# Row sums of softmax: two heads folded onto 64 rows each and summed by two f32r products

## The chip, the cores and the metric

The program runs on the 8 cores of one Trainium2 chip, each on its own 4 of the 32 batch entries; the cores exchange nothing. The metric is the device time of the slowest core in microseconds. The profile is of one execution; its rows below are of core 0 unless another core is named.

## The reference, cut to what matters

Cross-attention, then a feed-forward block, each with a residual. The change is in the softmax's denominator alone.

```python
x = x + attention(layernorm(x), ctx)            # x: 32 x 112 x 256, ctx: 32 x 375 x 256, 16 heads of 64
attn = clip(q @ k.T * 64 ** -0.5, -11, 11)      # per head: 112 queries, 375 keys
attn = softmax(attn)                            # the sum over the 375 keys is what is computed anew
out = (attn @ v) @ Wo + bo
x = x + ffn(layernorm(x))                       # five products with ternary weights, silu and two gelu
```

## The kernel before

**Tiling.** Heads go in pairs (two heads of 64 fill 128 rows); a core has 4 entries x 8 pairs = 32 pairs, in 8 groups of `GROUP = 4`. Keys lie on the partitions in three chunks of 128 (128, 128 and 119 used), so a score tile is keys x queries, and the sum over keys is a sum over partitions. f32r operands come as a high and a low part (`_hi` a copy rounded to f32r, `_lo` the difference), and products are made in two or three passes of such parts.

**One group `t`.** TensorE, in `group(t)`: row sums of the group before (`sum_rows(t - 1)`, L691), products with the values of the group before (`pv(t - 1)`, L704), scores of this group (`qk`, L679), three value projections (`project_v`, from group 1 on), key projections for the next group (`project_k`), in group 0 four query projections (`project_q`) behind two key projections, in groups 2, 4, 6 the output projection (`project_o`), in groups 0, 2, 4 the transposes of the next entry's context (L603), in 5 and 6 those of finished rows (L746). All projections share line L595 (`in_three`). ScalarE takes the exponentials (L993), the head of the normed output (L960), the value copies (L950), the key copies (L946), in group 0 a weight head (L1003) and the query copies (L955). VectorE takes the reciprocal of the sums before (L1198), the norm (L1207), the clip of the exponentials (L1180), and for each pair two additions that sum the three key chunks (L1190, L1193), giving `sums`, 128 keys x 2 heads x 112 queries; then the tail of the output (L1212), context statistics and norms. GpSimd has little: constants, the copy of the small vectors (L562), the bias on the residual (L571), two Newton square roots.

**Row sums.** For each pair and head, a product of `ones` (128 x 64) with `sums` (128 x 112, f32) puts the denominators on the 64 rows of that head: 8 f32 products a group, each two records in the trace, in half-width tiles. The last group sums 2 pairs so; its other two pairs (`FINAL`) take their sums straight from the clipped exponentials (L714).

**What sets the order.** Every engine runs its own list in the order written; a wait on a semaphore holds all behind it. PSUM has 8 banks: six for scores, and a ring of two (`RINGS = 2`) that the units K, V, Q, S (sums) and P (value products) take in turn, in the order of `USERS`. A unit opens when the unit two before it in the ring has been emptied: K, V and Q by ScalarE's copy, S by the reciprocal, P by the norm.

```python
RING = [u for u in USERS if u[0] in "KVQSP" and u not in PROLOGUE]
...
    if user in RING:
        return [RING.index(user) % RINGS]
...
                    for b in banks_of(user):
                        before = user_before(user, b)
                        if before is not None:
                            wait_emptied(pe, before, frees(before))
```

## Time and profile before

| | |
|---|---|
| median of 3 timed runs | 232.79 us (232.69 to 233.11) |
| profiled execution: span of its slowest core | 230.3 us (the eight cores: 227.8 to 230.3) |
| median of the runs above that span | 2.5 us |
| TensorE, its weight loads | 222.9 us (97%), 205.4 us (89%) |
| VectorE, ScalarE, GpSimd | 158.4 us (69%), 110.2 us (48%), 10.9 us (5%) |

The span runs from the first to the last instruction of a core; a timed run holds some time around it. Busy shares are averages over stages: a wait is read from the engine's timeline of the group that it lies in. In a timeline a row gives the start and the length of an instruction in us, its engine, line and operands, and in brackets how long its engine had been idle and what ended that.

### The profile page before, as it was taken

What the parts mean: (1) busy time and instruction counts of PE and PEld (TensorE: products, weight loads), DVE (VectorE), ACT (ScalarE), POOL (GpSimd) and SP (SyncE); (2) the same over time, 40 slices, a digit from 0 to 9 for tenths busy, and PEclk for the clock granted to TensorE, in tenths of its full rate; (3) what the DMA queues carried; (4) which work ended last, traced back from release to release, by engine and by line L of the source; (5) the groups of instructions that cost most, each with busy time, mean ns of one, the idle gap of its engine ahead of it and who ended that gap; (6) DMA issues with size and microseconds to landing.
All of it is one profiled execution on the core that took longest, in us unless ns stands there. A gap on an engine that the chain in (4) does not pass through costs nothing.

```text
span 230.3 us, 5482 instructions; the slowest of 8 cores (227.8 to 230.3 us)
## 1 busy us (share of the span) xinstructions
PE 222.9 (97%) x2270; PEld 205.4 (89%) x2270; DVE 158.4 (69%) x359; ACT 110.2 (48%) x197; POOL 10.9 (5%) x46
## 2 busy tenths in 40 slices
PE   7999999999999999999999999999999999999990
PEld 7888899899899898998998997999999989999990
DVE  3999688998907998539978089957999731333242
ACT  2568686643524626487496686129551121212200
POOL 1000600005000050000000000000000000000000
PEclk9999999999999999999999999999999999999998
DMA  6999876766746787766767100999000000000002
GB/s 129 248 352 284 255 158 160 143 144 142 139 108 210 231 230 242 202 212 141 167 141 165 66 3 4 269 276 336 37 0 0 0 3 0 0 0 0 3 21 64
DMA packets 13098, 30.42 MB, mean 132 GB/s; under 512 B 1424, under 2 KB 2960, under 8 KB 12816
## 3 DMA queue, kind: packets, MB, share of 16 engines
q1 hardware_dynamic: 12672, 29.68, 47.9%
q8 instruction: 20, 0.33, 0.6%
q10 hardware_dynamic: 400, 0.36, 0.5%
q14 instruction: 6, 0.05, 0.1%
HBM read 29.58 MB, written 11.99 MB: 181 GB/s over the span
## 4 chain that ended last, share of the span: by engine, by line
PE 91%; DVE 6%; issue 1%; ACT 0%; POOL 0%; POOLq 0%; DVEq 0%; ACTq 0%
PE banks L595 35%; PE banks L802 28%; PE banks L679 9%; PE banks L704 8%; PE banks L868 3%; PE banks L691 3%; PE banks L579 3%; PE banks L603 1%; DVE wkv_lo L1301 1%; DVE x_n L1173 1%; DVE x_stats L1161 1%; PE banks L723 1%; PE banks L714 1%; PE banks L746 0%; DVE ctxT_lo L1155 0%
## 5 line engine op out<-in xcount | busy, mean ns | idle before, releaser
L1098 ACT ACTIVATE full<-banks,smalls 128x448 f32<-128x448 f32 x16 | 9.9, 635 | 39.3 <-PE banks L802 39.3
L993 ACT ACTIVATE probs<-banks 128x672 f32<-128x672 f32 x32 | 20.9, 736 | 14.2 <-PE banks L679 14.1
L1198 DVE RECIPROCAL rden<-banks 128x448 f32<-128x448 f32 (+1 forms) x8 | 22.3, 2782 | 3.2 <-PE banks L691 3.2
L802 PE MATMUL banks<-b_lo,h 128*128 128x448 f32 x64 | 23.4, 365 | 0.0
L802 PE MATMUL banks<-b_hi,h 128*128 128x448 f32 x64 | 23.4, 365 | 0.0
L802 PE MATMUL banks<-a_hi,ff_early 128*128 128x448 f32 x64 | 23.3, 364 | 0.0
L802 PE MATMUL banks<-a_lo,ff_early 128*128 128x448 f32 x64 | 23.2, 362 | 0.0
L946 ACT COPY keys<-banks 128x375 f32<-128x375 f32 x32 | 15.0, 472 | 15.5 <-PE banks L595 15.5
L679 PE MATMUL banks<-q_full,keys 64*64 64x112 f32 x768 | 21.3, 260 | 0.0
L950 ACT COPY v<-banks 128x512 f32<-128x512 f32 x24 | 14.1, 588 | 13.7 <-PE banks L595 13.7
L679 PEld LDWEIGHTS banks<-q_full,keys 64*64 64x64 f32 x768 | 18.9, 133 | 2.0 <-issue 0.6
L595 PE MATMUL banks<-ctxT_hi,wkv_hi 128*128 128x376 f32 x60 | 20.4, 340 | 0.1
L595 PE MATMUL banks<-ctxT_hi,wkv_lo 128*128 128x376 f32 x60 | 20.1, 335 | 0.0
L595 PE MATMUL banks<-ctxT_lo,wkv_hi 128*128 128x376 f32 x60 | 20.1, 335 | 0.0
L595 PE MATMUL banks<-wkv_hi,ctxT_hi 128*128 128x512 f32 x48 | 19.5, 407 | 0.0
L595 PE MATMUL banks<-wkv_lo,ctxT_hi 128*128 128x512 f32 x48 | 18.7, 390 | 0.0
L704 PE MATMUL banks<-probs,v 128*64 128x112 f32 x360 | 18.7, 259 | 0.0
L595 PE MATMUL banks<-wkv_hi,ctxT_lo 128*128 128x512 f32 x48 | 18.7, 390 | 0.0
L1180 DVE TENSOR_SCALAR probs<-probs 128x672 f32<-128x672 f32 x32 | 15.5, 508 | 4.2 <-ACT probs L993 2.8
L704 PEld LDWEIGHTS banks<-probs,v 128*64 128x64 f32 x360 | 17.7, 136 | 0.0
L1409 DVE CAST a_hi<-full 128x448 fp32r<-128x448 f32 x8 | 3.1, 394 | 17.6 <-ACT full L1098 17.6
L1245 DVE TENSOR_TENSOR x<-banks,x 112x256 f32<-112x256 f32 x4 | 1.7, 424 | 18.4 <-PE banks L595 18.4
(166 smaller groups left out, 491.9 us busy)
## 6 DMA issues: line engine op xcount, KB each, us to landing
ff_copy<-in_ff_dram SPq DMA_DIRECT2D x44, 256.0 KB, 5.3
ff_early<-ff_copy SPq DMA_DIRECT2D x12, 512.0 KB, 4.7
h<-ff_copy SPq DMA_DIRECT2D x8, 512.0 KB, 9.5
ctx_in<-in_ctx_dram SPq DMA_DIRECT2D x3, 384.0 KB, 14.0
raw_q<-in_wq_dram SPq DMA_DIRECT2D x4, 256.0 KB, 9.6
raw_o<-in_wo_dram SPq DMA_DIRECT2D x1, 1024.0 KB, 13.6
w<-ff_copy SPq DMA_DIRECT2D x1, 1024.0 KB, 15.7
raw_kv_K<-in_wkv_K_dram SPq DMA_DIRECT2D x3, 256.0 KB, 9.5
```

Source lines behind the costliest of these rows:

```text
L579: nc.tensor.matmul(banks[:, 7, 0:P], ident[:], ident[:], start=True, stop=True)
L595: last = nc.tensor.matmul(out, a, b, start=start and n == 0, stop=stop and n == len(passes) - 1)
L679: last = nc.tensor.matmul(banks[first:first + HALF, slot_bank(g, h), c * NQ:(c + 1) * NQ], keys[rows, m, c * SP_ + first:c * SP_ + first + ...
L691: last = nc.tensor.matmul(ps[h * D:(h + 1) * D, n * NQ:(n + 1) * NQ], ones[0:SP_, :], sums[:, g % SUMS, h, :], start=True, stop=True)
L704: last = nc.tensor.matmul(ps[h * D:(h + 1) * D, n * NQ:(n + 1) * NQ], v[0:KEYS_IN[c], c, 2 * (g % PAIRS) + h, :], probs[0:KEYS_IN[c], g % ...
L802: made = nc.tensor.matmul(ps[:, cols], w_of(w[:, k, m * P:(m + 1) * P]), x_of(part[i][:, k, cols]), start=first and i == 0, stop=last and ...
L946: nc.scalar.copy(keys[:, m, 0:SK], bank(("K", e, m))[:, 0:SK]).then_inc(act_emptied, 1)
L950: nc.scalar.copy(v[:, c, 8 * half:8 * half + 8, :], bank(("V", e, half, c))[0:SP_, :].rearrange("p (h d) -> p h d", d=D)).then_inc(act_emp ...
L993: nc.scalar.activation(probs[:, g % PROBS].rearrange("p h c n -> p h (c n)"), banks[0:SP_, first:first + 2, 0:SC * NQ], ACT.Exp).then_inc( ...
L1098: nc.scalar.activation(full[:, m % 2, :], bank((name, m))[:, 0:ROWS], ACT.Gelu, scale=s[:, m:m + 1]).then_inc(act_emptied, 1)
L1180: nc.vector.tensor_scalar(p, p, float(np.exp(-CLIP)), float(np.exp(CLIP)), ALU.max, ALU.min).then_inc(clipped, 1)
L1198: nc.vector.reciprocal(rden[:, cols], bank(("S", t))[:, cols]).then_inc(rden_ready, 1)
```

## The change

For each pair the two halves of `sums` over the keys (rows 0 to 63 and 64 to 127) are added, head 0 onto rows 0 to 63 of `folded`, head 1 onto rows 64 to 127 (`fold_sums`, VectorE, two additions for all pairs of a group). ScalarE rounds `folded` to f32r (`head_of_fold`), GpSimd takes the difference (`tail_of_fold`), and TensorE multiplies a block matrix `blocks_r` (ones in the two 64 x 64 blocks on the diagonal) with the high and the low part, 4 x 112 columns at once. `head_of_fold` stands behind the first key copy of a group, and in the last group, which has no keys, behind the value copies. `rden` now shares the space of `oT`, `folded_lo` and `blocks` that of `folded`, and `seen` that of `xT_hi`.

```diff
@@ tiles
-        rden = sb("rden", [P, GROUP * NQ])
+        (folded_lo,), _ = over(place["next"], ("folded_lo", [P, GROUP, NQ], F32R))
+        (blocks,), _ = over(place["next"], ("blocks", [P, P], F32))
+        folded = sb("folded", [P, GROUP, NQ])
+        folded_hi = sb("folded_hi", [P, GROUP, NQ], F32R)
         oT = sb("oT", [P, GROUP * NQ])
+        rden = oT
...
+        blocks_r = sb("blocks_r", [P, P], F32R)
@@ gpsimd
+                def tail_of_fold(t):
+                    pairs = len(SUMMED_OF[t])
+                    pool.wait_ge(fold_headed, t + 1)
+                    nc.gpsimd.tensor_tensor(folded_lo[:, 0:pairs], folded[:, 0:pairs], folded_hi[:, 0:pairs], ALU.subtract
+                                            ).then_inc(fold_cut, 1)
...
+                nc.gpsimd.memset(blocks[:], 0.0).then_inc(blocks_set, 1)
+                pool.wait_ge(blocks_set, 1)
+                for h in range(2):
+                    part = slice(h * D, (h + 1) * D)
+                    nc.gpsimd.memset(blocks[part, part], 1.0).then_inc(blocks_set, 1)
+                pool.wait_ge(blocks_set, 3)
+                nc.gpsimd.tensor_copy(blocks_r[:], blocks[:]).then_inc(blocks_set, 1)
...
+                    tail_of_fold(t)
@@ tensor, sum_rows(t)
-                    for n, g in enumerate(SUMMED_OF[t]):
-                        pe.wait_ge(chunks_summed, g + 1)
-                        for h in range(2):
-                            last = nc.tensor.matmul(ps[h * D:(h + 1) * D, n * NQ:(n + 1) * NQ], ones[0:SP_, :],
-                                                    sums[:, g % SUMS, h, :], start=True, stop=True)
+                    pairs = len(SUMMED_OF[t])
+                    pe.wait_ge(fold_cut, t + 1)
+                    for n, part in enumerate((folded_hi, folded_lo)):
+                        last = nc.tensor.matmul(ps[:, 0:pairs * NQ], blocks_r[:], part[:, 0:pairs, :].rearrange("p g n -> p (g n)"),
+                                                start=n == 0, stop=n == 1)
@@ scalar
+                def head_of_fold(t):
+                    pairs = len(SUMMED_OF[t])
+                    act.wait_ge(halves_folded, 2 * t + 2)
+                    nc.scalar.copy(folded_hi[:, 0:pairs], folded[:, 0:pairs]).then_inc(fold_headed, 1)
...
-                    for unit in keys_of(t):
+                    for n, unit in enumerate(keys_of(t)):
                         empty_k(*unit)
+                        if n == 0:
+                            head_of_fold(t)
+                    if t == GROUPS - 1:
+                        head_of_fold(t)
@@ vector, sum_chunks(g)
-                        wait_ready(dve, ("S", group_of(g - SUMS)))
+                        dve.wait_ge(halves_folded, 2 * group_of(g))
...
+                def fold_sums(t):
+                    pairs = len(SUMMED_OF[t])
+                    dve.wait_ge(chunks_summed, GROUP * t + pairs)
+                    for h in range(2):
+                        part = slice(h * HALF, (h + 1) * HALF)
+                        nc.vector.tensor_tensor(folded[part, 0:pairs, :], sums[0:HALF, 0:pairs, h, :], sums[HALF:SP_, 0:pairs, h, :],
+                                                ALU.add).then_inc(halves_folded, 1)
...
                     for g in SUMMED_OF[t]:
                         sum_chunks(g)
+                    fold_sums(t)
                     if t:
                         tail_of_o(t - 1)
```

## Rows read from the trace of the kernel before

**Rows 1.** The page's part 4: the chain that ended last, shares by engine.
```profile
PE 91%; DVE 6%; issue 1%; ACT 0%; POOL 0%; POOLq 0%; DVEq 0%; ACTq 0%
```
**Rows 2.** Timeline of TensorE, end of group 1 and group 2's start.
```profile
51.33 0.99 PE L691 MATMUL banks<-sums,ones 128*64 128x112 f32 x16
52.14 2.49 PE L704 MATMUL banks<-probs,v 128*64 128x112 f32 x48
...
57.12 0.50 PE L595 MATMUL banks<-wkv_hi,ctxT_hi 128*128 128x512 f32 x1
```
**Rows 3.** Timeline of TensorE, query projections of group 0 (last of one, first of next).
```profile
32.39 0.36 PE L595 MATMUL banks<-xT_hi,wq_lo 128*128 128x448 f32 x1
32.59 0.36 PE L595 MATMUL banks<-xT_hi,wq_hi 128*128 128x448 f32 x1
```
**Rows 4.** Groups of instructions by line and shape: busy us, mean ns, idle before.
```profile
L1212 DVE TENSOR_TENSOR oT_lo<-oT,oT_hi 128x448 fp32r<-128x448 f32 x7 | 4.3, 620 | 0.0
...
L960 ACT CAST oT_hi<-oT 128x448 fp32r<-128x448 f32 x7 | 4.1, 583 | 0.0
```
**Rows 5.** Timeline of VectorE, group 0: the last sum and what follows it.
```profile
33.19 0.39 DVE L1193 TENSOR_TENSOR sums<-sums,probs 119x224 f32<-119x224 f32 x1
33.50 0.16 DVE L236 TENSOR_SCALAR newton_work<-mv 128x3 f32<-128x3 f32 x1
```
**Rows 6.** Timeline of ScalarE, group 0, from the first key copy.
```profile
30.55 0.47 ACT L946 COPY keys<-banks 128x375 f32<-128x375 f32 x1 [0.42 <-PE banks L595]
...
31.95 1.05 ACT L1003 CAST wkv_hi<-raw_kv_VH 128x1024 fp32r<-128x1024 f32 x1
32.90 0.54 ACT L955 COPY q_full<-banks 128x448 f32<-128x448 f32 x1
```
**Rows 7.** Instructions of line L571: ns least/median/most, first and last start.
```profile
L571 POOL TENSOR_TENSOR x<-x,bo_rows x4: 720/956/1190, 24.1 to 27.1; 112x256 f32<-112x256 f32 x4
```
**Rows 8.** Timeline of VectorE, before group 0.
```profile
21.77 0.68 DVE L1307 TENSOR_TENSOR wq_lo<-raw_q,wq_hi 128x512 fp32r<-128x512 f32 x1
...
24.31 2.19 DVE L1307 TENSOR_TENSOR wq_lo<-raw_q,wq_hi 128x512 fp32r<-128x512 f32 x2
```
**Rows 9.** Timeline of VectorE, end of group 1 and the reciprocal of its sums.
```profile
47.59 0.39 DVE L1193 TENSOR_TENSOR sums<-sums,probs 119x224 f32<-119x224 f32 x1
...
52.36 2.96 DVE L1198 RECIPROCAL rden<-banks 128x448 f32<-128x448 f32 x1 [0.23 <-PE banks L691]
```
**Rows 10.** Timeline of ScalarE, the fourth key copy of group 1.
```profile
51.43 0.47 ACT L946 COPY keys<-banks 128x375 f32<-128x375 f32 x1 [0.57 <-PE banks L595]
```
**Rows 11.** Timeline of TensorE, the row sums of the last group.
```profile
143.06 0.60 PE L691 MATMUL banks<-sums,ones 128*64 128x112 f32 x8
143.50 1.33 PE L714 MATMUL banks<-probs,ones 128*64 128x112 f32 x24
```
**Rows 12.** Timeline of ScalarE, the last value copy.
```profile
143.17 0.59 ACT L950 COPY v<-banks 128x512 f32<-128x512 f32 x1 [0.77 <-PE banks L595]
```
**Rows 13.** Timeline of GpSimd, set-up.
```profile
7.64 0.37 POOL L562 COPY smalls<-raw_first 128x40 f32<-128x40 f32 x1 [5.88 <-DMA raw_first<-in_first_dram]
```
**Rows 14.** Core 7 after its last product: stretch, us, engines, granted clock, DMA.
```profile
224.60:226.50 1.90, 0.00 (x1) 0.00 (x0) 0.85 (x2) 0.00 (x0) 0.00 (x0) 1.00 0.45 127
226.50:227.70 1.20, 0.00 (x0) 0.00 (x0) 0.00 (x0) 0.00 (x0) 0.00 (x0) 0.50 0.33 86
```
**Rows 15.** The same of core 0.
```profile
224.90:228.60 3.70, 0.00 (x0) 0.00 (x0) 0.85 (x2) 0.00 (x0) 0.00 (x0) 1.00 0.32 92
228.70:230.20 1.50, 0.00 (x0) 0.00 (x0) 0.00 (x0) 0.00 (x0) 0.00 (x0) 0.50 0.03 5
```
**Rows 16.** Core 3, warm-up products alone (L579): TensorE busy (instructions), weight loads, clock.
```profile
3.50:4.50 1.00, 1.00 (x7) 1.00 (x7) 1.00 0.86 91
4.50:5.50 1.00, 1.00 (x11) 1.00 (x11) 1.00 0.59 54
```
**Rows 17.** The same of core 0.
```profile
5.50:6.50 1.00, 1.00 (x7) 1.00 (x6) 1.00 0.87 207
```
**Rows 18.** Instructions of line L579 on core 0.
```profile
L579 PE MATMUL banks<-ident x38: 275/421/582, 1.5 to 9.1; 128*128 128x128 f32 x38
```

More of the change, by code:

```diff
@@ L327, in program @@
         sums = sb("sums", [SP_, SUMS, 2, NQ])
-        rden = sb("rden", [P, GROUP * NQ])
+        (folded_lo,), _ = over(place["next"], ("folded_lo", [P, GROUP, NQ], F32R))
+        (blocks,), _ = over(place["next"], ("blocks", [P, P], F32))
+        folded = sb("folded", [P, GROUP, NQ])
+        folded_hi = sb("folded_hi", [P, GROUP, NQ], F32R)
         oT = sb("oT", [P, GROUP * NQ])
+        rden = oT
         bo_rows = sb("bo_rows", [P, DIM])
+        xT_at = place["next"]
         xT_hi = sb("xT_hi", [P, KC, ROWS], F32R)
         xT_lo = sb("xT_lo", [P, KC, ROWS], F32R)
-        seen = sb("seen", [P, LOOK // 2])
+        (seen,), _ = over(xT_at, ("seen", [P, LOOK // 2], F32))
         k_end = place["next"] = max(place["next"], k_at + 4 * ROWS * (2 * HC + 4))
@@ L410, in program @@
         wo_heads, wo_cut = sem("wo_heads"), sem("wo_cut")
-        set_up, ident_set, zeros_set = sem("set_up"), sem("ident_set"), sem("zeros_set")
+        set_up, ident_set, zeros_set, blocks_set = (sem(n) for n in ("set_up", "ident_set", "zeros_set", "blocks_set"))
         ctx_loaded, x_loaded = [sem("ctx_loaded%d" % e) for e in range(E)], sem("x_loaded")
@@ L422, in program @@
         half_summed, chunks_summed = sem("half_summed"), sem("chunks_summed")
+        halves_folded, fold_headed, fold_cut = sem("halves_folded"), sem("fold_headed"), sem("fold_cut")
         rden_ready, o_normed = sem("rden_ready"), sem("o_normed")
@@ L904, in _ @@
                 pe.wait_ge(set_up, 6)
+                pe.wait_ge(blocks_set, 4)
                 for t in range(GROUPS):
```

## The prediction

> **What bounds the kernel now.** I read the chain of waits first, then TensorE's timeline around the row sums, then those of VectorE and ScalarE for the same groups, last GpSimd and the granted clock. The chain is TensorE's for 91% of the span [rows 1]; the reader is to see that a wait elsewhere costs nothing until it reaches TensorE, and that whatever stops TensorE counts in full. The row sums of a group of four pairs take 0.81 us: they start at 51.33 and the products with the values follow at 52.14 [rows 2]; there are seven such groups and a last one with half the columns.
>
> Two orders decide the rest. ScalarE takes its work in a fixed order: exponentials, value copies, key copies; a wait in it holds every copy behind it. And the units K, V, Q, S and P take two ring banks of PSUM in turn, so each opens only when the unit two before it has been copied out.
>
> **The change part by part.**
>
> *Row sums on TensorE.* Sixteen records (eight f32 products) go; two f32r products of 448 columns on a full array come. Six f32r products of 448 columns of the query projection run 0.20 us apart [rows 3], so the new sum takes 0.40 and saves 0.41. The switch between full array and half-width tiles stays one per group, before the value products instead of before the sums. The last group has half the columns on both sides and is taken up below.
>
> *The fold on VectorE.* Two additions of 448 columns per group. The nearest row is the 448-column subtraction, 620 ns [rows 4], for one of 448 columns with two SBUF inputs; half the partitions I take to change nothing. Successive independent operations start about 0.08 us before the end of the one ahead (33.19 + 0.39 against 33.50) [rows 5]. The pair therefore takes about 1.16 us. From below, the 224-column operation of 0.39 twice (0.8 us); from above, twice 0.62 with a contended port, 1.6 us. I take 1.16.
>
> *The head on ScalarE.* One copy of 448 columns per group, 583 ns [rows 4], in the queue between the first and the second key copy. This is where the change adds a wait: ScalarE can go on only when VectorE has folded all pairs of the group.
>
> Group 0 is the bad one. The first key copy of that group ends at 30.55 + 0.47 = 31.02 [rows 6]. VectorE's last sum starts at 33.19 and lasts 0.39 [rows 5], so the fold runs from 33.61 to 34.77, and ScalarE stands still for 3.7 us. Its head copy then runs from 34.80 to 35.38, the second key copy from 35.28 to 35.75. Queued behind it: that key copy, a 1.05 us weight copy and the query copies of 0.54 [rows 6]. TensorE's second query projection needs the bank of that second key unit. It started at 32.59 [rows 3] and now starts at 35.80: 3.21 us of standstill on the path. The next one needs the first query copy, which comes after the weight copy, at 37.13, while TensorE would be there at 37.00: 0.18 more with the hand-over. Sum for group 0: **+3.39**. VectorE's own lateness there (context rows normalised 1.2 us later) hides under it. If the fold were at its lower bound the sum is 3.0, at its upper 3.8.
>
> *The low part on GpSimd.* One subtraction of 448 columns. The only two-input rows of GpSimd are four additions of 256 columns, 720 to 1190 ns [rows 7]; while they ran, two VectorE subtractions that take 0.68 each alone took 2.19 together [rows 8], so I read the spread as shared access. In proportion to columns: 1.26 us alone, 2.08 beside two-input VectorE work.
>
> The Trainium skill (GPSIMD Engine Reference, 3.1 and 4.1) gives elementwise work with two inputs to VectorE, about twice as fast, with 4497 ns for 2048 columns on GpSimd; in proportion that is an estimate of 0.98 us for 448. With it instead of the rows' price the whole sum below would be 2.6 instead of 3.2 (0.5 less in group 1, 0.1 in the last). The slowest of the rows here, 1190 ns for 256 columns, is over twice that rate, so I keep the rows.
>
> *Where head and low part meet TensorE.* In groups 2, 4 and 6 the output projection lies between the keys and the next sums, and group 0 has its standstill: there the low part is ready in time and the sums of groups 0, 2, 4 and 6 save 0.41 each, **-1.64**. After groups 1, 3 and 5 the keys end right before the sums. In group 1 the last sum starts at 47.59 [rows 9], so the fold ends at 49.17, the head at 49.78, and the second key copy by 50.2, when its bank is wanted. The low part then lands between 51.1 (alone) and 51.9 (contended). The value products also need the bank of the fourth key unit, copied from 51.43 for 0.47 [rows 10]: not before 51.95, so at best 0.19 of the 0.41 is left against the 52.14 of before, and with the contended price 0.3 is lost. In group 1 VectorE is in long two-input work, in 3 and 5 in short operations: -0.3, +0.19 and +0.19. Together **-0.1**; bounds +1.0 (all contended, and their key banks late) and -1.2 (no wait at all).
>
> VectorE starts the reciprocal up to 1.2 us later in groups that had no slack (52.36 after 0.23 idle) [rows 9]. It frees the bank that the first value unit wants at 57.12 [rows 2]; 52.36 + 1.2 + 2.96 is 56.5. So it costs nothing; at 2 us later it would.
>
> *Last group.* No keys follow, so the head stands behind the last value copy: 143.17 + 0.59 [rows 12]. The head ends at about 144.05, the half-wide low part takes 0.63 and is seen at 144.75; TensorE wanted to go on at 143.06 [rows 11]. With two products of half the length (0.22) and 0.1 for the switch of tiles the next products start at 145.1 instead of 143.50 [rows 11]: **+1.6**; from 1.3 to 2.2 by the bounds of the low part. TensorE's own order sets this stretch, and the rest of the drain moves with it.
>
> *Set-up.* Five more GpSimd instructions ahead of the copy of the small vectors, which already waited 5.88 us for its transfer [rows 13]. Hidden unless they took over 5 us. No transfer is issued or moved by the change; the tiles laid over each other move no bytes.
>
> Sum without the clock: 3.39 - 1.64 - 0.1 + 1.6 = 3.25, **+3.2 us**. The span of 230.3 becomes 233.5; the median of the runs stands 2.5 above the span, so 232.8 becomes 236.0.
>
> **The clock.** All through the work the granted clock is 1.00 (2.4 GHz). It falls to 0.50 (1.2 GHz) when TensorE has stopped: on core 7 within 1.9 us of its last product, on core 0 not for 3.7 [rows 14, 15]. The new standstill is 3.0 us of idle TensorE, between the two, and eight cores each have their chance; the slowest sets the time. So I expect a fall on some cores. Its price: at the start the same warm-up products go 7 to a microsecond, and on core 3 from 4.5 us on 11; on core 0 it is still 7 at 5.5 to 6.5 [rows 16, 17]. (The clock column prints 1.00 there; I take the level from the counts.) Products begin at 1.5 [rows 18], so the low level lasted 3 to 5 us of work, and half of that is lost: 1.5 to 2.5. I take 2.0. The 1.7 us of idle in the last group are shorter than core 7's 1.9; I count no second fall.
>
> The Trainium skill (TensorE: Matmul & The Clock Gate, "HAM oscillation") warns of idle gaps between bursts of products because each brings the clock back to half and is paid anew. The trace agrees as far as the fall on core 7 after its last product goes; no row of before shows a fall in the middle. By that rule the time is 238.0, without it 236.0.
>
> Forecast: 232.8 + 3.2 + 2.0 = **238.0 us**.
>
> **The rivals.**
> 1. *The standstills come, the clock stays:* 236.0, from 234.8 to 237.2 by the bounds above. For it: core 0 kept its clock through 3.7 us without a product. Against: eight cores.
> 2. *Not slower: the head's wait in group 0 never reaches TensorE.* Place: the second query projection and its ring bank. If that bank came free without the second key copy, or the fold ended by 31.5 instead of 34.8, group 0 would cost nothing and the clock would stay: 232.8 - 1.64 - 0.1 + 1.6 = 232.7; were the last group's 1.6 hidden too, 231.1. It decides from the point at which 3.2 of the 3.4 us vanish. Against: the exponentials end late, and VectorE has eight sums to make after them.
> 3. *GpSimd far dearer than its rows:* if 448 columns of f32r took 4 us, groups 1, 3 and 5 would wait 2 to 2.5 each, the last 1.4 more: 238.0 + 8 = 246. For it: no row here writes f32r from GpSimd. Against: VectorE's f32r writes of 448 columns cost what its f32 writes do, about 0.62.
> 4. *A second fall in the last group:* 238.0 + 2.0 = 240.0.
>
> **How the numbers follow.** Forecast 0.58, rival 1 0.21, rival 2 0.07, rival 3 0.05, rival 4 0.09. The forecast's own range is 236.6 to 239.4 (1.5 to 2.5 for the clock, and the smaller bounds). The range 234.8 to 240.2 takes in rivals 1 and 4 for the most part and leaves out rivals 2 and 3 and a few hundredths of the others. A measurement of this kernel tells changes from about 0.2% (0.5 us) on: faster 0.03 and same 0.04 (rival 2 with and without the last group hidden), slower 0.93.
>
> **What would show it.** Each step has its sign in the profile after: ScalarE idle for 3.7 us after the first key copy of group 0, ended by VectorE's fold; TensorE idle for 3 us before the second query projection, ended by a key copy; a PEclk digit below 9 behind it; two sum products 0.20 us apart in each group; the value products after groups 1, 3 and 5 waiting for a key copy or for GpSimd; TensorE waiting on GpSimd for 1.5 us before the last sums; GpSimd's subtractions between 1.2 and 2.1 us. Wrong if TensorE has no gap in group 0, or if the fold takes well under 0.8 us.

## The result and the profile after

The changed kernel took 240.23 us (median) against 232.74 for the kernel before on the same chip: a ratio of 1.0312, interval 1.0290 to 1.0334, or 7.3 us more (6.7 to 7.8). Set on the 232.79 of the forecast's baseline the ratio is 240.05 (239.5 to 240.6); the forecast was 238.0 with a range up to 240.2. The direction and the first wait were as forecast, one step failed, the price was 2 us too small, and the time lies at the very top of the range, with the upper end of its interval beyond it. The runs below were made on several chips, so each is given as a ratio to the kernel before beside it. One run of the changed kernel had a die slowed (257.64 us) and is in its median but in no ratio, and in the last comparison one die was slowed in most runs of both kernels, so that no ratio is made of it.

The page of the profile after, slowest core (core 6): the span, TensorE, the granted clock in 40 slices, the chain's shares by engine.
```profile
span 238.1 us, 5311 instructions; the slowest of 8 cores (234.3 to 238.1 us)
...
PE 223.9 (94%) x2166; PEld 203.1 (85%) x2166; DVE 172.6 (72%) x375; ACT 113.7 (48%) x205; POOL 20.8 (9%) x58
...
PEclk9999995999999999999999999999999999999998
...
PE 81%; issue 7%; DVE 5%; ACT 2%; DMA 1%; POOL 0%; POOLq 0%; DVEq 0%
```
TensorE's share of the chain fell from 91% [rows 1] to 81%, and the clock has one slice at half, the seventh, from 35.7 to 41.7 us (238.1 / 40 is 5.95 a slice). Why core 6 is the slowest is mostly a matter of the clock; the three long waits are nearly the same on every core, so I read them first on core 0, whose clock stayed at 1.00 until after its last product. What TensorE waited for there (us in all, times, longest):
```profile
PE banks L616 <- ACT keys L968: 3.2, 1, 3.2
PE banks L712 <- POOL folded_lo L561: 1.8, 1, 1.8
...
PE banks L712 <- ACT keys L968: 0.6, 1, 0.6
```
Three waits that the kernel before does not have: one before a query projection (L616) in group 0, and two before row sums (L712), in the last group and in group 1.

**Group 0.** ScalarE on core 0 (start, us, operation, idle before and what ended it); answers to [rows 6]:
```profile
30.25 0.47 ACT L968 COPY keys<-banks 128x375 f32<-128x375 f32 x1 [0.42 <-PE banks L616]
34.63 0.56 ACT L992 CAST folded_hi<-folded 128x448 fp32r<-128x448 f32 x1 [3.90 <-DVE folded L1230]
35.10 0.47 ACT L968 COPY keys<-banks 128x375 f32<-128x375 f32 x1
```
TensorE on core 0, from the gap to the first value products of the group; answers to [rows 3]:
```profile
32.10 0.37 PE L616 MATMUL banks<-xT_hi,wq_lo 128*128 128x448 f32 x1
35.71 0.44 PE L616 MATMUL banks<-xT_hi,wq_hi 128*128 128x448 f32 x1 [3.24 <-ACT keys L968]
...
39.37 0.37 PE L616 MATMUL banks<-xT_hi,wq_lo 128*128 128x448 f32 x1
39.82 0.99 PE L624 MATMUL banks<-ident,ctx_n 128*128 128x128 f32 x6
40.56 0.45 PE L712 MATMUL banks<-folded_hi,blocks_r 128*128 128x448 f32 x1
...
41.16 2.54 PE L725 MATMUL banks<-probs,v 128*64 128x112 f32 x48
```
This is the forecast chain step by step: after the first key copy ScalarE stands for 3.90 us (forecast 3.7) until VectorE has folded, the second key copy comes behind the head, and TensorE is idle for 3.24 (forecast 3.0 to 3.2). What the forecast did not have is at 39.82: products that follow one another lie 0.20 apart, but the context transposes start 0.45 after the product ahead of them. They waited, for VectorE. VectorE on core 0 in the same stretch; answers to [rows 5]:
```profile
33.32 1.27 DVE L1230 TENSOR_TENSOR folded<-sums 64x448 f32<-64x448 f32 x2
...
35.23 0.17 DVE L243 TENSOR_TENSOR newton_work<-newton_work 128x3 f32<-128x3 f32 x1
35.43 1.01 DVE L245 SCALAR_TENSOR_TENSOR newton_work<-newton_work 128x3 f32<-128x3 f32 x1
36.47 0.66 DVE L247 SCALAR_TENSOR_TENSOR rstd<-newton_work,rstd 128x3 f32<-128x3 f32 x1
...
38.57 0.65 DVE L253 SCALAR_TENSOR_TENSOR rstd<-newton_work,rstd 128x3 f32<-128x3 f32 x1
```
and GpSimd on core 0: the low part of groups 0 and 1, the bias adds between, and the low part of the last group; answers to [rows 7]:
```profile
35.28 1.14 POOL L561 TENSOR_TENSOR folded_lo<-folded,folded_hi 128x448 fp32r<-128x448 f32 x1 [27.39 <-ACT folded_hi L992]
36.38 2.82 POOL L591 TENSOR_TENSOR x<-x,bo_rows 112x256 f32<-112x256 f32 x4
53.41 2.05 POOL L561 TENSOR_TENSOR folded_lo<-folded,folded_hi 128x448 fp32r<-128x448 f32 x1 [14.21 <-ACT folded_hi L992]
...
147.27 0.65 POOL L561 TENSOR_TENSOR folded_lo<-folded,folded_hi 128x224 fp32r<-128x224 f32 x1 [14.83 <-ACT folded_hi L992]
```
Operations on three columns, 0.17 us each in the kernel before, took 1.01 and then 0.65 to 0.67. The first ends at 36.44, where GpSimd's low part ends (36.42); the other four last as long as one of the four bias adds (2.82 / 4 = 0.70). The bias adds were there because GpSimd works in order: before the change they ran from 24.1 [rows 7], now they stand behind the first low part.

The Trainium skill (SBUF — State Buffer, "Who interferes with whom") says that a VectorE instruction with two SBUF inputs contends with a GpSimd instruction that reads SBUF, and calls the ports that they share an exclusive lock. The trace agrees: 1.01 us for three columns, over as the low part is.

**Groups 1, 3 and the last.** TensorE on core 0, answers to [rows 2, 11]:
```profile
55.60 0.44 PE L712 MATMUL banks<-folded_hi,blocks_r 128*128 128x448 f32 x1 [0.61 <-ACT keys L968]
...
87.27 0.37 PE L712 MATMUL banks<-folded_hi,blocks_r 128*128 128x448 f32 x1
87.47 0.37 PE L712 MATMUL banks<-folded_lo,blocks_r 128*128 128x448 f32 x1
87.99 2.25 PE L725 MATMUL banks<-probs,v 128*64 128x112 f32 x42
...
148.06 0.34 PE L712 MATMUL banks<-folded_hi,blocks_r 128*128 128x224 f32 x1 [1.78 <-POOL folded_lo L561]
...
148.45 1.38 PE L735 MATMUL banks<-probs,ones 128*64 128x112 f32 x24
```
Without a wait two sums lie 0.20 apart, as forecast (87.27 and 87.47, group 3). Group 1 waits 0.61; its low part, beside VectorE's two-input weight work, took 2.05 us (forecast 2.08) and ended at 55.46. The profile names the key copy, which ended at nearly the same time; an experiment below decides between them. In the last group the gap is 1.78 us.

**The account.** I take the start of each stage on TensorE, after minus before (core 0 of the kernel before), with the first scores of group 0 as common zero (26.24 against 26.54, so 0.30 is added to each difference). The forecast column is the sum of its terms without the clock (the last row is the sum as the prediction rounded it).

| stage starts | forecast | after, core 0 | after, core 6 |
|---|---|---|---|
| group 0, transposes | +3.39 | +3.92 | +6.32 |
| group 0, values | +2.98 | +3.70 | +5.92 |
| group 1, values | +3.28 | +4.34 | +6.46 |
| group 2, values | +2.87 | +4.10 | +6.78 |
| group 3, values | +2.68 | +4.13 | +6.81 |
| group 4, values | +2.27 | +3.78 | +6.45 |
| group 5, values | +2.08 | +3.62 | +6.30 |
| group 6, values | +1.67 | +3.38 | +6.06 |
| last group, products behind its sums | +3.27 | +5.25 | +7.93 |
| first of the feed-forward | +3.25 | +5.28 | +7.95 |

Cores 0 and 5, with no clock fall, end at +5.28 and +5.31; all the others between +6.33 and +8.19.

**The clock.** Core 6 in four stretches: us, busy (instructions) of TensorE, weight loads, VectorE, ScalarE, GpSimd, then the granted clock, DMA share and GB/s; answers to [rows 14].
```profile
32.80:35.20 2.40, 0.00 (x0) 0.00 (x0) 2.27 (x8) 0.31 (x1) 0.00 (x0) 1.00 0.93 137
35.30:42.00 6.70, 6.03 (x16) 5.40 (x17) 6.14 (x11) 4.53 (x9) 3.90 (x5) 0.50 0.73 145
42.10:50.00 7.90, 7.90 (x160) 6.86 (x159) 6.08 (x9) 5.13 (x9) 0.00 (x0) 1.00 0.81 155
```
and its products at the end of the slow stretch:
```profile
40.96 0.57 PE L616 MATMUL banks<-xT_lo,wq_hi 128*128 128x448 f32 x1
41.34 0.57 PE L616 MATMUL banks<-xT_hi,wq_lo 128*128 128x448 f32 x1
...
42.07 0.36 PE L616 MATMUL banks<-xT_lo,wq_hi 128*128 128x448 f32 x1
42.28 0.36 PE L616 MATMUL banks<-xT_hi,wq_lo 128*128 128x448 f32 x1
```
At 1.2 GHz the same products lie 0.37 to 0.38 apart, at 2.4 GHz 0.20. Behind the gap of group 0 the clock was at 0.50 for 6.83 us on cores 1 and 6, for 3.41 us on cores 2, 3, 4 and 7, and not at all on cores 0 and 5. Against core 0 the transposes are 2.40 us later on core 6 and 1.11 to 1.35 on the four with the shorter fall. Behind the 1.78 us of the last group it fell once more on cores 3 and 7, for 3.41 us and 1.65 us of delay. Not all of core 6's lateness is the clock: of the 2.40 us, 2.12 are left at the values of group 1, and half a microsecond comes in the scores behind them, where two products lie 0.52 apart (their neighbours 0.03) and the profile names nothing that TensorE waited for.

The Trainium skill (TensorE: Matmul & The Clock Gate, "HAM oscillation") has idle gaps between bursts of products bring the clock back to half, each paid anew. The trace agrees on six cores in group 0 and two in the last group, and not on cores 0 and 5, which had the same gaps.

### The profile page after: what moved, and what is told of

It is laid out like the page before. It is cut to its first block, busy times and chain, and to the rows that moved or that the text cites. A ratio compares the mean times of both kernels' runs of the same rounds, so it can differ in the third digit from the quotient of the medians.

```text
span 238.1 us, 5311 instructions; the slowest of 8 cores (234.3 to 238.1 us)
## 1 busy us (share of the span) xinstructions
PE 223.9 (94%) x2166; PEld 203.1 (85%) x2166; DVE 172.6 (72%) x375; ACT 113.7 (48%) x205; POOL 20.8 (9%) x58
## 4 chain that ended last, share of the span: by engine, by line
PE 81%; issue 7%; DVE 5%; ACT 2%; DMA 1%; POOL 0%; POOLq 0%; DVEq 0%
PE banks L616 32%; PE banks L823 27%; PE banks L700 7%; PE banks L725 7%; PE banks L889 3%; PE banks L624 1%; DMA ctx_in<-in_ctx_dram 1%; PE banks L712 1%; ACT probs L1020 1%; ACT keys L968 1%; DVE sums L1223 1%; PE banks L735 1%; DVE folded L1230 1%; DVE sums L1220 1%; PE banks L744 0%
## 5 line engine op out<-in xcount | busy, mean ns | idle before, releaser
L1236 DVE RECIPROCAL oT<-banks 128x448 f32<-128x448 f32 (+1 forms) x8 | 22.2, 2775 | 3.3 <-PE banks L712 3.3
L616 PE MATMUL banks<-ctxT_hi,wkv_hi 128*128 128x376 f32 x60 | 20.6, 344 | 0.0
L561 POOL TENSOR_TENSOR folded_lo<-folded,folded_hi 128x448 fp32r<-128x448 f32 (+1 forms) x8 | 9.9, 1237 | 119.5 <-ACT folded_hi L992 119.5
L616 PE MATMUL banks<-ctxT_lo,wkv_hi 128*128 128x376 f32 x60 | 20.1, 335 | 0.0
L616 PE MATMUL banks<-ctxT_hi,wkv_lo 128*128 128x376 f32 x60 | 20.1, 335 | 0.0
L616 PE MATMUL banks<-wkv_hi,ctxT_hi 128*128 128x512 f32 x48 | 19.6, 408 | 0.0
L616 PE MATMUL banks<-wkv_lo,ctxT_hi 128*128 128x512 f32 x48 | 18.8, 392 | 0.0
L616 PE MATMUL banks<-wkv_hi,ctxT_lo 128*128 128x512 f32 x48 | 18.8, 391 | 0.0
L1211 DVE TENSOR_SCALAR probs<-probs 128x672 f32<-128x672 f32 x32 | 15.0, 506 | 3.3 <-ACT probs L1020 2.4
```

What stands on the lines that cost most here:

```text
L561: nc.gpsimd.tensor_tensor(folded_lo[:, 0:pairs], folded[:, 0:pairs], folded_hi[:, 0:pairs], ALU.subtract).then_inc(fold_cut, 1)
L616: last = nc.tensor.matmul(out, a, b, start=start and n == 0, stop=stop and n == len(passes) - 1)
L1211: nc.vector.tensor_scalar(p, p, float(np.exp(-CLIP)), float(np.exp(CLIP)), ALU.max, ALU.min).then_inc(clipped, 1)
L1236: nc.vector.reciprocal(rden[:, cols], bank(("S", t))[:, cols]).then_inc(rden_ready, 1)
```

## The experiments

Theory at the start (A): group 0's head, standing ahead of the second key copy, makes the long gap; the gap brings the clock down; the last group's hand-overs cost the rest. Main rival (B): GpSimd's low part is what is late. "Late by" is always read as in the account above. On the chip of experiments 1 to 7 and 10 the granted clock also stood at 0.81 before or into group 0: in most runs from about 18 to 33 us on cores 0 to 3, and to 28.5 us at the latest on cores 4 to 7 (on some of these again for about 6 us from 53 to 55 us on). In experiment 2, where no clock falls to half in group 0, the transposes of that group are 4.20 to 4.23 us late on cores 0 to 3 and 3.93 to 3.94 on cores 4 to 7. So a step of group 0 on cores 0 to 3 is read there 0.3 us too late or more (in experiment 5, 0.48 to 0.62 against nothing), and the cores 4 to 7 are the better ones to compare with the changed kernel's core 0.

**1. The head of group 0 moved behind the second query copy.**
```diff
-                        if n == 0:
+                        if n == 0 and t:
                             head_of_fold(t)
 ...
                         head_of_wo(n)
+                        if n == 1:
+                            head_of_fold(t)
```


> The head of the fold of group 0 is moved from behind the first key copy to behind the second query copy; nothing else changes. Theory A (order and clock: ScalarE's wait in group 0 costs 3.9 us of TensorE, and the fall of the clock behind it 1 to 2.4 us more): TensorE has no gap over 1.2 us in group 0 (what is left is the context norm, about 1 us late behind the fold on VectorE), no core loses its clock there, and the time falls from 240.2 to about 235.5 (234.8 to 236.4). Theory B (GpSimd's work beside VectorE is the main loss): VectorE's short operations stay slow, group 0 is still over 2 us late, the time falls by less than 2 us, to 238.3 or more.

Measured: ratio 1.0345 (1.0313 to 1.0376), 8.1 us more than before and no better than the change. ScalarE's wait is gone and the key copy is on time, yet the transposes of group 0 are late by 3.89, as in the changed kernel. The gap had moved. Core 0 of the kernel before, the context norm on VectorE; core 7 of this run, VectorE from a root operation to the norm, then TensorE:
```profile
35.30 1.06 DVE L1131 TENSOR_SCALAR ctx_n<-ctx_in,mv,rstd 128x256 f32<-128x256 f32 x3
```
```profile
36.29 1.04 DVE L245 SCALAR_TENSOR_TENSOR newton_work<-newton_work 128x3 f32<-128x3 f32 x1
37.37 0.65 DVE L247 SCALAR_TENSOR_TENSOR rstd<-newton_work,rstd 128x3 f32<-128x3 f32 x1
...
40.09 1.06 DVE L1164 TENSOR_SCALAR ctx_n<-ctx_in,mv,rstd 128x256 f32<-128x256 f32 x3
```
```profile
40.65 1.35 PE L624 MATMUL banks<-ident,ctx_n 128*128 128x128 f32 x6 [3.73 <-DVE ctx_n L1164]
```
In the kernel before, the norm starts 1.80 us after the first operation behind VectorE's last sum (33.50 [rows 5] to 35.30). Here the fold is that first operation, and the norm starts 5.9 us after it (34.18 to 40.09): of the 4.1 more, 1.3 are the fold and 2.8 root operations beside GpSimd (3.63 us for the last five of them, which took 0.83). Of what is new on the way to TensorE in group 0 there are two chains, not one, and each alone is more than 3 us late: key copies through ScalarE, and the context norm through VectorE. Theory A was wrong as it stood. The clock fell to half behind this gap on seven cores.

**2. Warm-up products in the gap of group 0.** Sixteen products of the identity on itself stand in the wait; no step of the change is taken away.
```diff
+                        if m == GROUP + 1:
+                            wait_emptied(pe, ("QK", 2), "E")
+                            warm(16)
                         project_q(m)
```


> Sixteen warm-up products of the identity (about 0.18 us each at full clock, 2.9 us) run on TensorE in the gap of group 0, into a score bank that is free there; their result is not used. The standstill stays, the idle time goes. Theory A: no core's clock falls in group 0, every core is about 5.3 us later than before at the end (as the two cores of the profile without a fall are), plus 1.7 us where the clock falls in the last group; the time is 238.0 to 239.5, about 1.5 us less than with the change. Theory B (the clock is a by-product, contention makes the loss): the time stays within 0.5 us of 240.2.

Measured: 1.0249 (1.0230 to 1.0269), 5.8 us more. The steps are as late as in the changed kernel (transposes +3.94 on core 7, feed-forward +5.20, against +3.92 and +5.28), no core's clock falls to half in group 0, and two fall in the last group. Keeping TensorE busy through a wait it has anyway is worth about 1.5 us (0.63% between the two ratios, whose intervals do not meet).

**3. GpSimd's bias adds ahead of the first low part.**
```diff
-                    if t == 1:
+                    if t == 0:
                         pool.wait_ge(bo_in, 16)
```


> GpSimd adds the bias to the residual before its first low part instead of after it, at 24 us, as in the kernel before. Theory A: VectorE's five short operations of the root in group 0 take 0.17 us each again instead of 0.65 to 1.0, the context is normed about 2 us earlier, and TensorE's transposes of group 0 no longer wait for it: 0.25 us less, 239.9. Theory B: this contention is the extra loss, 1.5 to 2 us less, 238.5.

Measured: 1.0329 (1.0283 to 1.0374), no gain that can be told. Core 3, VectorE:
```profile
37.36 1.07 DVE L245 SCALAR_TENSOR_TENSOR newton_work<-newton_work 128x3 f32<-128x3 f32 x1
38.47 0.16 DVE L247 SCALAR_TENSOR_TENSOR rstd<-newton_work,rstd 128x3 f32<-128x3 f32 x1
```
One root operation waits for the low part, the other four are back at 0.16 to 0.17: it was the bias adds that held those four. But the key bank's gap of 3.04 to 3.26 us covers it, and the transposes are late by 3.95 on this core, the only one whose clock did not fall to half; its clock stood at 0.81 until 32.9, so whether the expected 0.25 us came is not shown.

**4. The low part on VectorE in groups 0 to 6.**
```diff
+                def tail_of_fold_here(t):
+                    pairs = len(SUMMED_OF[t])
+                    dve.wait_ge(fold_headed, t + 1)
+                    nc.vector.tensor_tensor(folded_lo[:, 0:pairs], folded[:, 0:pairs], folded_hi[:, 0:pairs], ALU.subtract
+                                            ).then_inc(fold_cut, 1)
 ...
+                    if t < GROUPS - 1:
+                        tail_of_fold_here(t)
```


> VectorE makes the low part in groups 0 to 6 (behind the tail of the output), GpSimd only in the last group; the bias is then added at 24 us again. Theory A: group 1 loses its wait for GpSimd (0.6 us of gap, VectorE and GpSimd no longer beside each other), group 0 its 0.25 us; groups 3 and 5 may pay 0.1 to 0.3 each for VectorE's 0.6 us more. Standstill and clock stay: 239.5 (239.0 to 240.2). Theory B: 3 us or more less, 237 or under.

Measured: 1.0389 (1.0338 to 1.0439), 9.1 us more. On core 5, without a clock fall, the kernel gains 0.6 against the change (feed-forward +4.67 instead of +5.28). The largest step is group 1 (from its predecessor's scores to its values -0.13 instead of +0.59), whose sums now follow without a wait:
```profile
55.37 0.36 PE L713 MATMUL banks<-folded_hi,blocks_r 128*128 128x448 f32 x1
55.57 0.37 PE L713 MATMUL banks<-folded_lo,blocks_r 128*128 128x448 f32 x1
```
The fourth key copy, which the profile names, ended at 56.04 there, behind the start of both. So the 0.61 of group 1 was GpSimd's contended low part, not the key copy that the profile names. The slowest core shows why the time is no better: its clock was at half for 6.83 us in group 0 and 3.41 in the last group, and its feed-forward is late by 9.24. That fits a clock that falls on some cores and not on others for the same gap; why this kernel drew worse over its runs is not shown. Rival B by itself does not make the loss: with GpSimd out of groups 0 to 6 the key bank's gap of 2.85 to 3.26 us stays.

The revised theory A: 3.8 us of group 0 from two parallel chains, 0.6 of group 1 from GpSimd, 1.8 of the last group from hand-overs, a gain of about 1 in groups 2 to 6, and the clock on top.

**5. Group 0 with the old sums** (in this and the next three of their kind a tuple names the groups that keep the sixteen products with the ones; counts follow):
```diff
+PLAIN = (0,)
 ...
+                    if t in PLAIN:
+                        for n, g in enumerate(SUMMED_OF[t]):
+                            pe.wait_ge(chunks_summed, g + 1)
 ...
-                    pe.wait_ge(fold_cut, t + 1)
+                    else:
+                        pe.wait_ge(fold_cut, folds_to(t) + 1)
```


> Group 0 keeps the sixteen products with the ones; the other seven groups are folded as in the changed kernel. Theory A (group 0 costs 3.7 us of waiting by itself, and its idle time costs the clock as well): the two-step delays of group 0 go, TensorE is never idle for 1 us before 54 us, no core has a clock of 0.50 there, and the last product ends 1.4 us behind that of the kernel before on a core without a clock fall (5.3 - 3.9, with group 1 between +0.3 and +0.6 as now). With a clock fall in the last group on some core, as now on two, the slowest core is 3 us behind. Time: 1.4 to 3.1 us over the kernel before. Theory B (the folding costs in every group, group 0 is only the first): group 1 takes over the gap of 3 us, and the time stays 5 us or more over the kernel before.

Measured: 1.0110 (1.0088 to 1.0131), 2.6 us more. On core 5 group 0 is on time (+0.01), group 1 costs 0.65 by itself, groups 2 to 6 give back 1.1, the last group costs 1.81, and the feed-forward is late by 1.47. Against the changed kernel's 5.28 that is 3.8 for group 0. No fall to half in group 0; three cores fall in the last group.

**6. The last group with the old sums.**
```diff
+PLAIN = (7,)
```


> The last group keeps its products with the ones; groups 0 to 6 are folded. Theory A (the last group's wait for the folded sums and their two parts is worth 1.8 us on every core, and only that wait brings the second clock fall): the gap of 1.78 us ahead of the last sums shrinks to what the kernel before has there (none above 0.2 us), no core falls to 0.50 behind 140 us, and the time is 5 to 6 us over the kernel before (3.5 of it in products, the rest the clock of group 0). Theory B (VectorE is what is late there, with or without the fold, since the groups ahead have delayed it): the gap stays above 1 us and the time stays 7 us over.

Measured: 1.0174 (1.0157 to 1.0191), 4.1 us more. TensorE's wait there is gone, the last group costs 0.0 (+4.37 at its scores, +4.38 behind its sums, core 2) and no core falls there, so the 1.8 us are the wait for GpSimd's parts. The time is a microsecond under the expectation; the clock fell to half in group 0 on all eight cores.

**7. Three moves in group 0:** the head as in 1, the bias adds as in 3, and the low part of group 0 alone on VectorE, behind the context norm.
```diff
                         normalise_ctx(NORM_AT[t])
                     if t == 0:
+                        first_tail_of_fold()
                         tail("VH")
```


> All groups folded as in the changed kernel, but group 0 with three moves at once: its head on ScalarE stands behind the second query copy (no key copy waits for it), its low part is made by VectorE behind the norm of the second context, and GpSimd's bias adds run first, so that nothing of GpSimd runs beside VectorE's root operations of three columns. Theory A (group 0 has two chains that are each more than 3 us late, one through ScalarE's key copies and one through VectorE's context norm, whose root operations are held up by GpSimd's low part, so that mending one alone bares the other): the root operations take 0.17 us each again, the context norm is late by the fold alone (1.3 us), TensorE's longest gap in group 0 is 1.0 to 1.6 us, the values of group 0 start 0.9 to 1.3 us later than before instead of 3.7, no clock fall in group 0; the time is 2.4 to 4.2 us over the kernel before. Theory B (the late fold itself is the cause, and every step behind it is late by the same 3 us): the gap of over 3 us stays somewhere in group 0 and the time stays 7 us over.

Measured: 1.0177 (1.0150 to 1.0203), 4.1 us more. Core 2, VectorE and then TensorE:
```profile
37.49 0.16 DVE L247 SCALAR_TENSOR_TENSOR rstd<-newton_work,rstd 128x3 f32<-128x3 f32 x1
...
39.27 0.62 DVE L1238 TENSOR_TENSOR folded_lo<-folded,folded_hi 128x448 fp32r<-128x448 f32 x1
```
```profile
38.85 0.99 PE L625 MATMUL banks<-ident,ctx_n 128*128 128x128 f32 x6 [0.47 <-DVE ctx_n L1165]
40.03 0.44 PE L713 MATMUL banks<-folded_hi,blocks_r 128*128 128x448 f32 x1 [0.18 <-DVE folded_lo L1238]
```
The transposes are late by 1.38 on cores 0 to 3 and by 1.09 to 1.25 on cores 4 to 7, about the fold; the longest gap in group 0 is 0.47 to 0.97 on the eight cores, below what was expected, the values of the group start 1.29 to 1.57 late, a little above it, and no clock falls to half. The head alone left the transposes late by 3.89, the bias adds alone by 3.95, the low part on VectorE (which freed the root operations too) by 3.68; the three together took 2.5 to 2.8 of the 3.9 away. That is what two chains of about one length do: each hides the other.

**8. The same without the third move:** the low part of group 0 stays on GpSimd.

> The three moves in group 0 without the third: the head on ScalarE behind the second query copy, GpSimd's bias adds first, but the low part of group 0 stays on GpSimd, beside VectorE's root operations. Theory A (one subtraction of GpSimd holds up one root operation for as long as it lasts, the bias adds held up four more): one root operation takes 1.0 us and the rest 0.17; the transposes of group 0 start 2.2 to 2.5 us later than before (1.38 with all three moves and 0.9 more), with a TensorE gap of 1.4 to 2.0 us; a clock fall on some cores, none of the 6.8 us kind; the time is 4.8 to 6.5 us over the kernel before. Theory B (GpSimd's low part is as bad as in the changed kernel): the gap stays at 3.4 us or more.

Measured: 1.0212 (1.0180 to 1.0243), 4.9 us more. Core 0, VectorE and TensorE:
```profile
35.59 1.09 DVE L245 SCALAR_TENSOR_TENSOR newton_work<-newton_work 128x3 f32<-128x3 f32 x1
36.72 0.16 DVE L247 SCALAR_TENSOR_TENSOR rstd<-newton_work,rstd 128x3 f32<-128x3 f32 x1
```
```profile
38.07 0.99 PE L624 MATMUL banks<-ident,ctx_n 128*128 128x128 f32 x6 [1.85 <-DVE ctx_n L1164]
```
The transposes are late by 2.01, below the 2.2 to 2.5 expected, and 0.9 more than with the three moves on core 5 (1.10; no core of this run had its clock at 0.81): one root operation held up for as long as GpSimd's subtraction lasts. The clock fell to half on two cores behind this gap.

**9. Warm-up products in both waits:** the sixteen of 2, and eight in the last group, into the bank that the sums then overwrite.
```diff
+                    if t == GROUPS - 1:
+                        for _ in range(8):
+                            nc.tensor.matmul(ps[:, 0:P], ident[:], ident[:], start=True, stop=True)
                     pe.wait_ge(fold_cut, t + 1)
```


> The changed kernel with warm-up products of the identity in both of TensorE's waits: 16 in group 0, as before, and 8 in the last group, whose result is overwritten. No step of the change is taken away. Theory A (the time over the kernel before is 5.3 us of late steps on every core, and all else is the clock that falls behind the two waits): no core shows a clock of 0.50 between 25 us and its last product, all eight cores end their products within 0.7 us of one another against the first scores, 5.2 to 5.5 us later than before, and the time is 5.0 to 5.6 us over the kernel before, below the 5.8 of the fillers in group 0 alone. Theory B (the cores differ for another reason than the clock): the slowest core stays 7 us or more behind.

Measured: 1.0193 (1.0168 to 1.0219), 4.5 us more (3.9 to 5.1), a little under the expectation. No core's clock falls before its last product, and all eight cores start the feed-forward late by 5.05 to 5.14, where the changed kernel's spread from 5.28 to 8.19. These products take away no step of the change, and the falls and the spread go with the idle time: so the clock is what sets the cores apart, but for stops like that of core 6. Of the 7.3 us the late steps are 5.1 by the trace (4.5 by the time, 3.9 to 5.1), and the clock, with such stops, is the rest: 2.2 by the trace, 2.8 by the time.

**10. Only groups 2 to 6 folded.**
```diff
+PLAIN = (0, 1, 7)
```


> Groups 0, 1 and 7 keep the products with the ones, groups 2 to 6 are folded, GpSimd's bias adds stand where the kernel before has them. Theory A (in groups 2 to 6 the fold, its head and its low part are hidden, and the two products take less time than the sixteen): each even group gains 0.2 to 0.4 us and the odd ones between nothing and 0.2, together 0.9 us; no TensorE gap above 0.7 us and no clock fall that the kernel before lacks: 0.7 to 1.1 us under the kernel before, a ratio of 0.995 to 0.997. Theory B (the gains read in the changed kernel are slack that its late TensorE gave VectorE and ScalarE, which had 4 us more time there): with TensorE back on its old schedule the hand-overs of fold, head and low part come late in the odd groups, whose sums stand right behind the scores, and the time is the same as before or above it.

Measured: **0.9954 (0.9937 to 0.9971)**, 1.1 us faster than the kernel before, and faster than the changed kernel by 3.5%. Core 0, the sums of group 2:
```profile
68.98 0.45 PE L726 MATMUL banks<-folded_hi,blocks_r 128*128 128x448 f32 x1
69.26 0.36 PE L726 MATMUL banks<-folded_lo,blocks_r 128*128 128x448 f32 x1
69.55 2.53 PE L739 MATMUL banks<-probs,v 128*64 128x112 f32 x48
```
The sums take 0.57 there against 0.82 for sixteen products. Read at the start of each group's value products, the lead on the kernel before grows by 0.42, 0.35 and 0.28 in groups 2, 4 and 6, shrinks by 0.04 in group 3 and grows by 0.16 in group 5; the feed-forward starts 1.11 earlier, and 1.03 to 1.05 on five other cores.

**11. Only groups 2, 4 and 6 folded.**
```diff
+PLAIN = (0, 1, 3, 5, 7)
```


> Groups 2, 4 and 6 alone are folded. Groups 3 and 5 gained 0.02 and 0.16 us where groups 2 to 6 were folded, so theory A (each group's gain is its own, the odd ones have no time between their keys and their sums) gives 0.9 us under the kernel before, 0.2 less than with groups 2 to 6, a ratio of 0.996, not to be told from the 0.9954 of those. Theory B (the fold in the odd groups delays the even ones behind them through VectorE's reciprocal): more than 1.3 us under the kernel before.

Measured: 0.9992 (0.9966 to 1.0019), no gain in time that can be told: a little outside A, and not B. In the trace the feed-forward starts 0.43 and 1.01 us earlier on cores 1 and 5, but the slowest, core 4, is late by 1.30: TensorE stopped for 0.98 and 0.47 us within the scores, where the profile names nothing it waited for. The changed kernel has such stops too, 0.53 us on core 4 and 0.26 on core 6. Of sixteen such stops of over 0.2 us in the traces of the kernels with a fold, thirteen lie in the scores of group 2, between 59 and 64 us. What they are stays open, and so does how much of a gain of 1 us they hide.

**12. The kernel of 10 once more**, since 11 left a doubt whether a gain of 1 us reaches the slowest core.

> The same kernel as the one with groups 2 to 6 folded, timed once more, since the version with groups 2, 4 and 6 alone showed no gain in time, though its stages start up to 1.0 us earlier on cores whose TensorE never stands still. Theory A (the gain of 1.1 us is real and the slowest core keeps most of it): the ratio is between 0.993 and 0.998 again and its interval ends below 1. Theory B (the slowest of eight cores is set by chance stops of TensorE within the scores, 0.3 to 1.0 us long, which hide a gain of this size): the interval takes in 1.

Measured: medians of 235.96 against 237.11 us, no ratio. On cores 4 to 7 alone, the slowest one's span has a median of 231.0 against 231.8; in 10 it was 230.1 against 231.15. The same sign and about the size, but this run alone settles nothing.

The clock in the profiled runs, cores that fell to 0.50 behind the gap:

| kernel | gap of group 0, us | fell | gap of last group, us | fell |
|---|---|---|---|---|
| changed | 3.24 | 6 of 8 | 1.78 | 2 |
| head late | 3.40 to 3.73 | 7 | 1.78 | 3 |
| fillers | filled | 0 | 1.78 | 2 |
| bias first | 3.04 to 3.26 | 7 | 1.78 | 1 |
| low on VectorE | 2.85 to 3.26 | 5 | 1.84 | 2 |
| group 0 plain | none | 0 | 1.78 | 3 |
| last group plain | 2.90 to 3.25 | 8 | none | 0 |
| two moves | 1.84 | 2 | 1.78 | 4 |
| three moves | 0.47 to 0.97 | 0 | 1.78 | 0 |

A gap of 1.8 us cost the clock on 19 of 72 cores, one near 3.2 on 33 of 40.

## Why the prediction was nearly right, and where it was not

Right, with its row: the head in ScalarE's order ahead of the second key copy, waiting for VectorE; the wait's way through the key bank to TensorE; the clock behind it; 0.20 us between two f32r sums; GpSimd at 2.05 (2.08 forecast) beside two-input VectorE work; the last group's order, in which the head ends at 147.19 by the trace and by the forecast (144.05 + 3.44 - 0.30). Rival 2 (not slower) failed where it was said it would be decided: the fold ends at 34.6, not by 31.5. Rival 3 failed, GpSimd's low part is no dearer than its rows (1.14 to 1.25 in groups 0 and 2 to 6, 2.05 in group 1).

From the 4497 ns for 2048 columns that the Trainium skill (GPSIMD Engine Reference, 3.1) has, the estimate for these 448 columns was 0.98 us; the trace has 1.14 and more, so the measurement decides.

The mis-sized terms, on a core without a clock fall (+3.25 forecast, +5.28 measured):

- *Group 0, +3.39: measured +3.92.* The step that failed is "VectorE's own lateness there (context rows normalised 1.2 us later) hides under it". The norm was 4.2 late, 1.4 behind the fold and 2.8 beside GpSimd (one root operation of 1.01 and four of 0.65 to 0.67, all 0.17 before), and 0.24 of it came out from under the gap; once the gap was mended, all of it did. Of the rest, 0.2 is the key bank (the fold took 1.27 instead of 1.16, and the key copy's end reached TensorE 0.14 later) and 0.1 a first product that takes 0.28 instead of 0.20 to the next. Bias adds of GpSimd that have nothing to do with the sums were moved behind a wait, and the forecast did not follow them: it named what is queued behind the wait for ScalarE and not for GpSimd.
- *Sums of groups 0, 2, 4, 6, -1.64: measured -1.32.* In groups 2 and 4 they save 0.41 and 0.40, in group 0 0.22 and in group 6 0.29.
- *Groups 1, 3, 5, -0.1: measured +0.37.* (In the prediction the single figures -0.3, +0.19 and +0.19 are gains, and the sum is a time.) Group 1 +0.59 instead of +0.3 (GpSimd's price was right; 0.14 from its end to TensorE and 0.08 for the first product behind a wait were not counted), group 3 -0.02, where the value products waited for the fourth key copy (from 87.67, where the second sum's 0.20 were over, to 87.99), group 5 -0.20 as forecast.
- *Last group, +1.6: measured +1.81.* Head to low part 0.08, low part to TensorE 0.14.
- *Not in the sum: +0.5.* In groups 0 to 6 the value products take 0.05 us more to the next scores (41.16 to 43.62, against 37.76 to 40.17 in the kernel before), and 0.13 was lost ahead of the transposes of group 2.

*The clock, +2.0: 2.4 at the transposes and 2.1 further on, on the slowest core of the profile,* and 2.2 to 2.8 by the run with warm-up products in both waits. The argument (a fall on some cores, and the slowest sets the time) held. That the size did too is in part luck: the stretches at half clock were 3.41 or 6.83 us long, not 3 to 5, and in group 0 they cost 1.1 to 2.4 us, nearer a third of their length than the half that was taken. "The 1.7 us of idle in the last group are shorter than core 7's 1.9; I count no second fall" failed: it happens, on two of eight cores here; rival 4, which had it, came nearest to the time (240.0) and got only 0.09, but the slowest core of the profile is not one of the two. So the chance that a gap costs the clock is not read from one core's end, where the row only shows one draw. *Set-up:* the diff and the trace have four more GpSimd instructions, not five; hidden as forecast.

The gain that the change offered is there: 1.1 us in the five groups where the fold, its head and its low part lie under other work.

## What to carry to other kernels

A cheaper operation on the busy engine bought with a chain across three others paid here only in the stages where the chain's inputs are early; look at each stage alone and leave the old form in the first and the last, where there is nothing to hide it. When a wait goes into an in-order queue, follow all that stands behind it on every engine in the chain, also work that has nothing to do with the change; if mending one late chain brings nothing, look for a second one of the same length beside it. Where TensorE must wait for 2 to 3 us (here 1.78 were enough on some cores), price the clock by cores: the slowest of eight takes the worst draw.

## What was not expected of the hardware

A VectorE operation on three columns took 1.01 to 1.09 us beside a GpSimd subtraction of 448 columns, 0.65 to 0.67 beside adds of 256 columns, and 0.17 alone. TensorE's clock fell behind gaps as short as 1.78 us, on 19 of 72 cores, and came back after 3.41 us on most and after 6.83 on some. Idle gaps of 3.24 us, the same to the hundredth on all eight cores of one run, were followed by no fall, a short one or a long one.
